# Four attentions with heads of 16, rewritten on 32-row tiles with their columns laid out twice

**Trace summary.** One profiled execution on the slowest core, in us unless ns is written; L12 is line 12 of the kernel. 1 busy time (PEld: TensorE's weight loads), 2 busy tenths in 40 slices (PEclk: granted clock), 3 DMA queues, 4 the chain that ended last, 5 costly groups with the idle time before them and its releaser, 6 DMA issues. The chain is left out here.

```text
span 2314.1 us, 38160 instructions
## 1 busy us (share of the span) xinstructions
PE 1891.0 (82%) x12474; PEld 1444.7 (62%) x12474; DVE 1392.0 (60%) x2736; ACT 801.8 (35%) x2173; POOL 373.1 (16%) x338
## 2 busy tenths in 40 slices
PE   0599999984883929998699999996888596699987
PEld 0245555553662627777588888885776364488874
DVE  3456666655564256887566676666777223477772
ACT  1254455431441313444243343333344132243330
POOL 0000000000001123221122232222331102322210
PEclk9999999995895958999799999997989698699995
DMA  4000000005001120000111111102321601100000
GB/s 164 28 14 8 7 7 7 0 1 172 1 0 40 55 65 17 18 7 1 55 37 52 39 36 53 37 19 78 88 63 32 212 6 44 53 15 14 7 7 18
DMA packets 73645, 91.09 MB, mean 39 GB/s; under 512 B 12242, under 2 KB 61515, under 8 KB 73292
## 3 DMA queue, kind: packets, MB, share of 16 engines
q1 hardware_dynamic: 69644, 78.84, 11.1%
q0 software_dynamic: 3904, 11.01, 1.4%
HBM read 81.58 MB, written 8.26 MB: 39 GB/s over the span
## 5 line engine op out<-in xcount | busy, mean ns | idle before, releaser
L739 ACT ACTIVATE a_probs<-ps,a_nmax 112x375 f32<-112x375 f32 (+1 forms) x512 | 290.7, 571 | 371.8 <-DVE a_nmax L921 360.2
L906 DVE COPY a_probsT<-ps 125x336 f32<-125x336 f32 (+1 forms) x512 | 250.1, 499 | 143.2 <-PE ps L601 142.6
L601 PEld LDWEIGHTS ps<-ident,a_probs 112*125 112x125 f32 (+1 forms) x1536 | 228.9, 189 | 110.6 <-issue 87.7
L601 PE MATMUL ps<-ident,a_probs 112*125 112x112 f32 (+1 forms) x1536 | 257.6, 278 | 44.9 <-DVE a_probsT L906 44.9
L921 DVE TENSOR_REDUCE a_nmax<-ps 112x2 f32<-112x750 f32 (+1 forms) x256 | 238.7, 933 | 23.9 <-PE ps L640 10.2
L1271 PE MATMUL ps<-e_x_high,e_w_high 128*114 128x448 f32 (+1 forms) x432 | 160.7, 372 | 23.7 <-DVE e_down_low L1396 14.2
L638 PE MATMUL ps<-a_k_high,a_qm_high 128*112 128x376 f32 x384 | 163.0, 425 | 12.4 <-POOL a_k_low L514 9.8
L1273 PE MATMUL ps<-e_x_high,e_w_low 128*114 128x448 f32 (+1 forms) x432 | 159.3, 369 | 0.0
L1272 PE MATMUL ps<-e_x_low,e_w_high 128*114 128x448 f32 (+1 forms) x432 | 159.2, 369 | 0.0
L218 PE MATMUL ps<-ident,xn 112*128 112x112 f32 x144 | 29.2, 397 | 155.4 <-DVE xn L178 143.4
L503 POOL TENSOR_TENSOR a_qm_low<-a_q_low,a_mask 128x896 fp32r<-128x896 f32 x48 | 108.1, 2272 | 262.4 <-DVE a_q_low L889 262.4
(11 more groups left out here) (340 smaller groups left out, 3983.3 us busy)
## 6 DMA issues: line engine op xcount, KB each, us to landing
e_w_loaded<-in_L_ffn_W SPq DMA_DIRECT2D x36, 341.0 KB
e_up<-in_L_ffn_W SPq DMA_DIRECT2D x16, 512.0 KB, 7.4
e_down<-in_L_ffn_W SPq DMA_DIRECT2D x16, 512.0 KB, 8.9
a_cT<-in_ctxT SPq DMA_DIRECT2D x16, 375.0 KB, 3.0
e_down_loaded<-in_L_ffn_W SPq DMA_DIRECT2D x18, 228.0 KB
e_up<-in_L_ffn_w SPq DMA_DIRECT2D x8, 512.0 KB, 10.1
e_down<-in_L_ffn_w SPq DMA_DIRECT2D x8, 512.0 KB, 9.8
sorted_out<-e_rows POOLq DMA_DIRECT2D x28, 128.0 KB, 2.0
```

The source lines that it names most:

```text
L601: last = nc.tensor.transpose(ps[0:kt, PT_BANKS[k % PTS], t * TQ:(t + 1) * TQ], probs[:, k % 4, at:at + kt], ident[0:TQ, 0:TQ])
L739: nc.scalar.activation(probs[:, k % 4, :], ps[0:TQ, k % 4, 0:nk], ACT.Exp, bias=nmax[:, p, k:k + 1], accum_out=sums[:, p, k:k + 1]).then_i ...
L906: nc.vector.tensor_copy(probsT[0:rows, k % 8, :], ps[0:rows, PT_BANKS[k % PTS], 0:NT * TQ]).then_inc(pT_copied, 1)
```

**Timings so far.**

| what | us |
|---|---|
| median of three runs | 2314.84 |
| profiled execution, own time | 2315.93 |
| its span | 2314.1 |
| TensorE busy in the span | 1891.0 (82%) |
| VectorE busy | 1392.0 (60%) |
| ScalarE busy | 801.8 (35%) |
| GpSimd busy | 373.1 (16%) |
| self attention, exponentials from, to | 570.6 to 700.4 |
| linear, slices of 25 us with exponentials | 875 to 1100 |
| raw, the same | 1575 to 1800 |
| rope, the same | 2000 to 2250 |

**Reference program.**

```python
def _L1_xattn_ref(query, key, value, Wq, bq, Wk, bk, Wv, bv, Wo, bo):
    ...
    Q = (query @ Wq + bq).reshape(B, Lq, NHEAD, D_K).transpose(0, 2, 1, 3)
    K = (key @ Wk + bk).reshape(B, Lk, NHEAD, D_K).transpose(0, 2, 1, 3)
    V = (value @ Wv + bv).reshape(B, Lk, NHEAD, D_K).transpose(0, 2, 1, 3)
    scores = jnp.einsum('bhqd,bhkd->bhqk', Q, K) * scale
    attn = jax.nn.softmax(scores, axis=-1)
    context = jnp.einsum('bhqk,bhkd->bhqd', attn, V)
    context = context.transpose(0, 2, 1, 3).reshape(B, Lq, D_MODEL)
    return context @ Wo + bo
...
x = x + jnp.tanh(g_xattn[1]) * _L1_xattn_ref(_layernorm(x, axis=-1), ctx_1024, ctx_1024, ...)
```

**Patch.** A new function, heads_of_16, takes the place of attention for the four. Each head's 16 columns are laid out twice in a group of 32 rows, so a chunk of 128 rows holds four heads. One row group then carries the products high x high and low x high, and a second matmul high x low. Scores are computed twice: by query, two heads at a time, for the maximum; and by key, where two spare rows of each group subtract the maximum, so that the exponential's result is already laid out for the product with the values. A column of ones beside the values gives the sums. There are no transposes of probabilities and no copies of them. The expert weights are loaded within the experts' own phase.

```diff
+def heads_of_16(nc, core, tag, kind, A, x, gate, xn, xnT, before, out=None):
...
+    CH, W, hd, wide = 4, 4 * TQ, 16, 32
+    nk = TQ if self_ else CK
+    wide_k = TQ if self_ else CK + 1
+    tiles = [(0, TQ)] if self_ else [(t * KT, KT) for t in range(3)]
+    NT = len(tiles)
+    kt = tiles[0][1]
+    scale = {"self": 0.25, "linear": 0.25, "raw": 1.0, "rope": 0.125}[kind]
+    S_BANKS, ST_BANKS, PIECE_BANKS, OUT_BANK = (0, 1), (2, 3, 4, 5) if raw else (2, 3, 4), (6,) if raw else (5, 6), 7
+    G = len(ST_BANKS)
+    PAIRS = 2 if self_ else 2 * CH
+    U = 1 if self_ else 2
+    ROUNDS = 2 if self_ else CH * CH * NT // G
+    NB = len(PIECE_BANKS)
+    KPARTS = 1 if self_ else CH
+
+    SLOTS_ = {"self": 8, "raw": 12}.get(kind, 16)
...
+    rounds_at = {0: 0, 4: 1} if self_ else {r: r for r in range(ROUNDS)}
+    scores_at = {"self": {1: 0, 3: 1}, "raw": {0: 0, 1: 1, 3: 2, 4: 3, 6: 4, 7: 5, 9: 6, 10: 7}}.get(kind, {2 * p: p for p in range(PAIRS)})
+    outputs_at = {"self": {3: (0, (0, 1)), 7: (0, (2, 3))}, "raw": {2: (-1, (3,)), 5: (0, (0,)), 8: (0, (1,)), 11: (0, (2,))}}\
+        .get(kind, {2: (-1, (3,)), 6: (0, (0,)), 10: (0, (1,)), 14: (0, (2,))})
+    copy_at = {"self": 0}.get(kind, 3)
...
+    ahead = {"k": 2, "s": 2, "d": 2, "q": 2, "r": 2, "v": 1, "m": 1, "T": -1, "B": -1, "O": -1}
+    of = lambda name, it: it + (0 if name == "m1" else ahead[name[0]])
+    FIRST = -2
...
+                elif kind == "k":
+                    for k in range(KD):
+                        last = nc.tensor.matmul(bank[:, 0:CK], wk[:, k, i * P:(i + 1) * P], ctxT[n % CTX][:, k, :], start=k == 0, stop=k == KD - 1)
...
+                elif kind == "m":
+                    pe.wait_ge(nm_ready, U * n + i + 1)
+                    for ch in range(CH // U):
+                        last = nc.tensor.transpose(bank[:, cut(ch)], nm2[i][:, ch, :, :].rearrange("q j r -> q (j r)").bitcast(FP32), ident[0:TQ, 0:TQ])
...
+            def scores(n, p):
+                g = PAIRS * n + p
+                if p == 0:
+                    pe.wait_ge(q_parts_ready, n + 1)
+                    pe.wait_ge(q_marked_ready, n + 1)
+                if self_ or p % 2 == 0:
+                    pe.wait_ge(keys_ready, KPARTS * n + (1 if self_ else p // 2 + 1))
+                if g:
+                    pe.wait_ge(max_ready, g)
+                chunks, half = (range(CH), p) if self_ else ((p // 2,), p % 2)
+                for ch in chunks:
+                    for queries, keys, first in ((q_parts[n % 3], key_high[n % 3], True), (q_marked[n % 3], key_low[n % 3], False)):
+                        for j in range(2):
+                            rows = slice(wide * (2 * half + j), wide * (2 * half + j + 1))
+                            at = ch * TQ if self_ else 0
+                            last = nc.tensor.matmul(ps[0:TQ, S_BANKS[j], at:at + wide_k], queries[rows, ch, :], keys[rows, ch, :], start=first, stop=not first)
+                last.then_inc(scores_ready, 1)
+
+            def round_(n, r):
+                g = ROUNDS * n + r
+                if r % (ROUNDS // U) == 0:
+                    was_read(pe, f"m{r // (ROUNDS // U)}", n)
+                if self_:
+                    if g:
+                        pe.wait_ge(probs_ready, 2 * g - 1)
+                    rows_of = [[(2 * r + j, ch, 0, ST_BANKS[(2 * g + j) % G], ch * TQ) for j in range(2)] for ch in range(CH)]
+                else:
+                    if g:
+                        pe.wait_ge(probs_ready, g)
+                    rows_of = [[(u % 4, u // (4 * NT), u // 4 % NT, ST_BANKS[u % G], 0) for u in range(G * r, G * r + G)]]
+                for units, (keys, queries, first) in itertools.product(rows_of, ((key_high[n % 3], q_parts[n % 3], True), (key_low[n % 3], q_shifted[n % 2], False))):
+                    for j, ch, t, bank, to in units:
+                        at, rows = tiles[t]
+                        part = slice(wide * j, wide * (j + 1))
+                        last = nc.tensor.matmul(ps[0:rows, bank, to:to + TQ], keys[part, ch, at:at + rows], queries[part, ch, :], start=first, stop=not first)
+                last.then_inc(round_ready, 1)
+
+            def outputs(n, groups):
+                for i in groups:
+                    pe.wait_ge(probs_ready, EXPS * n + (i + 1) * EXPS // CH)
+                    if i == 0:
+                        if raw:
+                            pe.wait_ge(v_ready, n + 1)
+                        else:
+                            was_read(pe, "v0", n)
+                            if not self_:
+                                was_read(pe, "v1", n)
+                        if n:
+                            pe.wait_ge(heads_copied, n)
+                        else:
+                            pe.wait_ge(v_ones, 2)
+                    for t, (at, rows) in enumerate(tiles):
+                        for part in range(4):
+                            ch, j = (part, i) if self_ else (i, part)
+                            u = 4 * j + ch if self_ else 4 * NT * ch + 4 * t + j
+                            last = nc.tensor.matmul(ps[part * wide:(part + 1) * wide, OUT_BANK, cut(i)], v[n % 2][:, t, 4 * ch + j, :],
+                                                    probsT[0:rows, u, :], start=t == 0, stop=t == NT - 1)
+                    last.then_inc(heads_ready, 1)
...
+            def low_keys(n, i):
...
+                if not rope:
+                    g_.tensor_scalar(to[:, one, 0:nk], key_rest[:, one, :], first_half, key_marks, ALU.mult, ALU.add).then_inc(keys_ready, 1)
...
+            def high_queries(n):
...
+                    nc.scalar.activation(q_high[:], q_full[:], ACT.Copy, scale=scale).then_inc(q_high_ready, 1)
...
+                nc.scalar.activation(q_first[:], q_high[:].bitcast(FP32), ACT.Copy, scale=first_half).then_inc(q_first_ready, 1)
...
+            def exponentials(n, r):
+                g = ROUNDS * n + r
+                act.wait_ge(round_ready, g + 1)
...
+                if n and r % (ROUNDS // CH) == 0:
+                    act.wait_ge(heads_ready, CH * (n - 1) + r // (ROUNDS // CH) + 1)
+                nc.scalar.activation(probsT[:, G * r:G * r + G, :], ps[0:kt, ST_BANKS[0]:ST_BANKS[0] + G, 0:TQ], ACT.Exp).then_inc(probs_ready, 1)
...
+            def maximum(n, p):
+                dve.wait_ge(scores_ready, PAIRS * n + p + 1)
+                u = p // (PAIRS // U)
+                if n and p % (PAIRS // U) == 0:
+                    dve.wait_ge(nm_ready, U * (n - 1) + u + 1)
+                if self_:
+                    v_.tensor_reduce(nmax[:, 2 * p:2 * p + 2, :], ps[0:TQ, 0:2, 0:W].rearrange("q j (c k) -> q j c k", c=CH), AX.X, ALU.max,
+                                     negate=True).then_inc(max_ready, 1)
+                else:
+                    v_.tensor_reduce(nmax[:, p // 2, p % 2 * 2:p % 2 * 2 + 2], ps[0:TQ, 0:2, 0:nk], AX.X, ALU.max, negate=True).then_inc(max_ready, 1)
+                if (p + 1) % (PAIRS // U):
+                    return
+                dve.wait_ge(max_ready, PAIRS * n + p + 1)
+                if n:
+                    made(dve, f"m{u}", n - 1)
+                mine = nmax[:].rearrange("q j c -> q c j") if self_ else nmax[:, CH // U * u:CH // U * (u + 1), :]
+                v_.tensor_copy(nm2[u][:, :, :, 16], mine).then_inc(nm_high_ready, 1)
+                dve.wait_ge(nm_high_ready, U * n + u + 1)
+                v_.tensor_tensor(nm2[u][:, :, :, 17], mine, nm2[u][:, :, :, 16].bitcast(FP32), ALU.subtract).then_inc(nm_ready, 1)
...
+                elif kind == "m":
+                    if n >= 2:
+                        dve.wait_ge(round_ready, ROUNDS * (n - 1))
+                    some = slice(CH // U * i, CH // U * (i + 1))
+                    dve.wait_ge(q_marked_ready, n + 1)
...
-    def trickle(self):
-        return self.landed[0], [self.loads(0, e) for e in range(EXPERTS)]
...
+        W = SortedWeights(nc, c, core, tag, A, C, F)
...
-            for p in range(1, C):
+            for p in range(C):
+                if p:
+                    sp.wait_ge(up_ready, 1)
                 for e in range(E):
                     for to, src in W.loads(p, e):
...
-            attention(nc, core, "a1", "linear", {**const, **sub("L1_xattn_", projections), "mask": A["mask_quarter"]},
+            heads_of_16(nc, core, "a1", "linear", {**const, **sub("L1_xattn_", projections)},
                       x, gate(1), xn, xnT, lambda: layernorm_all(nc, core, "l2a", x, xn, xT=xnT, settle=True))
...
+    r["ctxT_twice"] = c(a["ctx_1024"].transpose(0, 2, 1)[:, twice].reshape(B, 4, P, CK).transpose(0, 2, 1, 3))
...
+    for n in ("Wq", "Wk"):
+        r[f"L1_xattn_{n}"] = c(a[f"L1_xattn_{n}"][:, twice])
...
+    r["twice_all"] = c(np.eye(D, dtype=f32)[:, twice])
+    r["twice"] = c(r["twice_all"][:P, :2 * P])
+    row = rows % 32
+    most = 1.5 * 2.0 ** 127
+    r["marks"] = np.stack([row < 16, row >= 16, (row == 16) | (row == 17), row == 18, most * (row == 18),
```

(126 more changed lines are left out.)

316 lines of the change are left out of this document (306 added, 10 removed), and 4 rows, old and new, of the table where.

**Effect.** Slower: a run takes 2.4% more time than it did.

The kernel after takes 2371.59 us (median of four runs, 2365.2 to 2371.8) against 2314.38 us: 1.0243 times the time before, with a 95% interval of 1.0222 to 1.0263. It is slower by 57 us. Its profiled execution took 2371.8 us, with a span of 2369.8 us. TensorE is busy for 1941.7 us of it, VectorE for 1177.8 instead of 1392.0, ScalarE for 805.6, GpSimd for 443.8.

What follows compares the result with a forecast made beforehand. TensorE was taken to bound the four attentions; 160 us saved over eight batches, against four fills and drains of about 10 us each and a few us for expert weights, gave about 115 us less: 2200 us, between 2080 and 2310.

Steps and rivals of the forecast that it cites:

- The fill: Start and end of the four attentions: a deeper pipeline is filled and drained four times, about 10 us each.
- Linear and rope lose about 4 us a batch: Linear and rope attentions: removed less added work makes each batch about 4 us shorter.
- transposes and scores: TensorE, per head: three transposes and three masked score matmuls removed, about 0.83 us a head, 13 us a batch.
- row tiles (matmuls on 32 of the 128 rows) overlap as the column tiles do: New score matmuls: with overlap, 5.4 and 8.6 us a batch fall to about 2.7 and 3 us.
- The doubled keys: Linear attention's key projection: doubled key columns cost another 3 us.
- queries and flips: Added work beside the doubled key columns: about 1 to 2 us.
- Raw loses 7 us a batch: Raw attention, which has no projections: each batch becomes 7 us shorter.
- The strongest way to slower: Row tiles do not overlap, or less dense TensorE gets a lower clock: about 2345 us; chance of slower 0.24.
- Self loses 5 us a batch: Self-attention: each batch becomes 5 us shorter.
- Expert weights loaded later: Expert weights no longer loaded during the attentions: a cost of a few us.
- VectorE's copies: VectorE in the attentions: sixteen copies of 0.496 us removed, 8 us a batch.

**Why the prediction was wrong.**

The forecast was 115 us less, and the kernel took 57 us more. The main cause of that loss is what each cross-attention now pays once. Scores are computed twice, by query for the maximum and by key for the exponentials, and the by-query scores of the first batch fill a pass of their own before the first by-key round can start: 28.5 us in linear, 15.3 in raw and 24.7 in rope, 68.5 us in all. With half of the batches left out in new and old kernel alike the new one was still 53.2 us behind, against 57 with all of them, so nearly none of the loss grows with the batches.

Against the forecast the miss is 172 us, and most of it is savings that did not come. By the batch 160 us were forecast, and by the spacing of the outputs about 33 came: 35 in self, 7.5 in linear, 2.7 in rope, and 13 lost in raw. What is paid once came to about 90 us, where 45 had been set aside.

- **The fill was mis-sized.** The prediction put "about 10 us each" on filling and draining a deeper pipeline. Measured, the first output of linear, raw and rope comes 38, 28 and 36 us later, because of the pass of by-query scores and next projections. The low clock in linear, 0.58, is the smaller part. With matmuls on the full array that nothing reads put into the fills of linear and rope the clock rose to 1.00, and the first output of linear came only 8 us sooner, though the added matmuls themselves cost 2.3 us there; that of rope came 1 us sooner.
- **"Linear and rope lose about 4 us a batch": measured 0.94 and 0.34.** The terms removed in linear were right or better: 15.1 us of transposes and scores instead of 13, and waits shorter by 0.9. What failed is the step that row tiles (matmuls on 32 of the 128 rows) overlap as the column tiles do. The prediction had 2.7 us for the by-query scores and 3 us for the by-key rounds; they take 4.0 and 5.0. The doubled keys cost the 3 us forecast, queries and flips 2.5 instead of 1 to 2, values, their product and the output another 0.6. The row behind that step was misread: records of 261 ns of which 192 take 6.1 us do overlap, but so do those of matmuls on the full array (0.34 us long, 0.17 us apart), and from start to start a column tile took 0.029 us, only 1.7 times faster than its width gives at that rate. The prediction's own terms for linear also add up to 2 to 3 us, not 4.
- **"Raw loses 7 us a batch": it takes 1.6 us more, 27.1 instead of 25.5.** The failed step is the clock, taken as unchanged: it was granted 0.57 in place of 0.86 to 0.93. With three full-array matmuls put ahead of each of the batch's six pieces of such work (query projection, flips, output) the clock was 1.00 and the batch's own work took 18 us, about what the forecast had. At up to 9 us a batch, 72 over eight, the clock here takes back as much as the kernel lost; it is an upper bound, because some waits lay hidden behind the added matmuls.
- **The clock also fell at the ends of linear and rope, a cost that the sum did not have.** Where the projections of further batches run out, linear was granted 0.61 from 1040 to 1065 us, 1.00 before, and the output of that stretch came 29.85 us after the one before it instead of 26.63, with less work. This too is paid once for each attention; no run prices it.
- **The strongest way to slower came largely true in both halves, at a chance of 0.24.** It named row tiles that do not overlap, or a lower clock because TensorE is less dense, and gave 2345 us. Its own terms (one more us a batch in three attentions, 4 to 5 us of projections and queries in two, 40 us of fills, against 40 saved in self) add up to about 2410. Nor was TensorE less busy where the clock fell: in raw it was busy for 23.92 of 25 us, before for 21.96.
- **"Self loses 5 us a batch" came nearly true:** 13.7 us instead of 18.1, and 24 us from the layer norm ahead of it to the one behind it. With the change made there alone the kernel took 2298.7 us against 2313.3, faster by 0.55% (0.33 to 0.77). Part of it may be clock, and luck: from 575 to 650 us it was granted 0.79 to 0.89 before and 0.95 to 1.00 after, and no run parts the two.
- **Expert weights loaded later cost nothing visible:** the stages outside of the four attentions together gained 5 us.
- VectorE's copies did vanish (214 us less busy), and bought nothing in linear and rope: there TensorE was busy for 24 of 25 us before and after.

On overlap, the Trainium skill, "TensorEngine Tiling (Array Packing)", section "Theoretical Speedup", gives up to four times for a dimension of at most 32. The traces do not reach it here. A matmul of 376 columns started every 0.17 us before; estimated from that by width, one of 112 columns is 0.05 us. In linear a by-key matmul takes 0.052 us from start to start with three row tiles in turn, in raw at full clock 0.040 with four, and a by-query matmul of 376 columns 0.125 with two: 1.0, 1.3 and 1.4 times. The same page's section "Key Properties" says that a change of tiling mode drains the engine. The traces are in line with that: in linear a group of full-array records takes 0.03 to 0.2 us longer to the next start when row tiles follow it than it did before (values 1.06 us instead of 0.87, output 1.91 instead of 1.78), about 1.0 us a batch. That it is the drain is not shown.

What is left open: whether raw without the added matmuls, but at full clock, would run at 18 us a batch or nearer to 20, since its waits are then no longer covered; how much of raw's own fill is clock; and which property of the row-tiled work keeps the clock low, since the runs and the stages differ in how much full-array work stood beside it and in nothing finer.

**What to carry to other kernels.**

A rewrite that adds a pass to a pipeline is to be priced by that pass, at the length that a batch has in the profile, times the number of stages that start anew: here 15 to 28 us for three stages of eight batches each, more than any of the three saved by the batch. Work that is taken off a dense engine may also take away what held its clock up, so look in each stage at what dense work is left. And the overlap of one shape of tile is no price for another, nor is the length of a record a price at all: from start to start column tiles ran at 1.7 times the rate that their width gives, row tiles at 1.0 to 1.4 times.

**What the runs showed of the hardware.**

TensorE was busy for 23.92 of 25 us in the raw attention and was still granted 0.57, a mean of its levels of 1.2 and 2.4 GHz. With one full-array matmul of 512 columns put ahead of each of six pieces a batch it was granted 0.66 to 0.89, and with three 1.00, from 1675 to 1850 us. In the linear attention projections, values and output went on between the row tiles, and the clock stayed at 1.00 from 890 to 1045 us. When the projections ran out it fell, to 0.51 from 1045 to 1065 us, with TensorE busy for 17.7 of 20. In its fill it fell to 0.50 behind a wait of 4.7 us for the split queries and stayed there for some 20 us, though TensorE was busy all the time.

The matmuls of 112 columns on 32-row tiles, in float32r, took 0.052 us each in the linear attention, by the column what those of 376 columns took before (0.17 us). Four full-array records of the values took 1.06 us to the next start with row tiles behind them, and 0.87 with transposes.
